# A perceiver block with a mixture of experts on one core: mixture stage by groups of 32 tokens, first stage with unpadded keys, weight loads in another order

## What was changed

In stage A the key weights lose their padding (two tiles of columns in place of four), and the scores against the void key come from 16 more columns of the value product (weights folded once, `wv1_void`) in place of four products by `void_k`. The loads are put in another order: round -1 waits for the keys' weights, then for a front set; the rest is waited for ahead of round 0; loads for stage C and of the relative bias go out between rounds 0 to 3. In stage B the selection works by four row groups of 32 tokens, f2 by 64x64 quadrants without the diagonal operand, and the return to tokens by four column groups of 32; banks, the order of the loops and the engines of some moves change, and the norms of the first two blocks are made in the chunk before. Stage C's set-up on VectorE moves behind its round -2.

```diff
+            load(wkv0[:, :, 0:INNER], halves(L0x["w_kv"])[:, :, 0:INNER], a_keys_loaded)
...
+            load(wkv0[:, :, INNER:2 * INNER], halves(L0x["w_kv"])[:, :, INNER:2 * INNER], a_front_loaded)
+            load(wq0[:, :, :], halves(L0x["w_q"]), a_front_loaded)
...
+            for r in range(4):
+                round_a(r)
+                if r == 0:
+                    load_c_weights()
+                else:
+                    if r == 1:
+                        store_rel()
+                    load_rel(range((r - 1) * SQ // 3, r * SQ // 3))
+            with sp.Fori(4, ROUNDS - 2) as r:
+                round_a(r)
...
-                    for qk, (bank, made) in enumerate(((q1_ps, q1_made), (k1_ps, k1_made))):
-                        products([(tile(t), lambda h, t=t: wqk_pad[:, h, qk, t].rearrange("p j c -> p (j c)"),
-                                   lambda h: xn1T[:, h, :]) for t in range(T)])(bank).then_inc(made.sem, 1)
+                    products([(tile(t), lambda h, t=t: wq_pad[:, h, t].rearrange("p j c -> p (j c)"),
+                               lambda h: xn1T[:, h, :]) for t in range(T)])(q1_ps).then_inc(q1_made.sem, 1)
+                    products([(tile(u), lambda h, u=u: wk1[:, h, u].rearrange("p j s c -> p (j s c)"),
+                               lambda h: xn1T[:, h, :]) for u in range(T // 2)])(k1_ps).then_inc(k1_made.sem, 1)
...
+                    fill(right, products([(slice(0, D), lambda h: xn1T[:, h, :], lambda h: wv1[:, h, :]),
+                                          (slice(D, D + H), lambda h: xn1T[:, h, :], lambda h: wv1_void[:, h, :])]), 1 if ahead else 0)
...
-                    for t in range(T):
-                        last = pe.matmul(void_ps, q1T[:, t, :], void_k[:, t].rearrange("p j t -> p (j t)"),
-                                         start=t == 0, stop=t == T - 1)
...
-            pe.wait_ge(c_small_loaded, 16 * (3 + J))
+            pe.wait_ge(consts_loaded, 64)
             pe.matmul(rel_ps, rel_bias_sb, bucket_sb, start=True, stop=True).then_inc(rel_made, 1)
             pe.wait_ge(rel_moved, 1)
-            pe.wait_ge(consts_loaded, 16)
+            pe.wait_ge(a_keys_loaded, 16)
+            round_a(-1, False, True, True)
             pe.wait_ge(a_weights_loaded, n_a_weights[0])
-            round_a(-1, False, True, True)
+            pe.wait_ge(a_setup, 4)
...
                 def select(i):
...
                     for h in range(DH):
-                        last = pe.matmul(sel_ps[:, h, :], xnb[:, i, h * P:(h + 1) * P],
-                                         perm[:, i % 2].rearrange("p g e -> p (g e)"), start=True, stop=True)
+                        for dh in range(2):
+                            half = slice(dh * 64, (dh + 1) * 64)
+                            for j in range(J):
+                                toks = slice(HS * j, HS * (j + 1))
+                                last = pe.matmul(sel_ps[half, j, h, :], xnb[toks, i, h * P + dh * 64:h * P + (dh + 1) * 64],
+                                                 perm[toks, i % 2].rearrange("p g e -> p (g e)"), start=True, stop=True)
...
-                    for half in range(2):
-                        for m in range(4):
-                            ep = 8 * q + 4 * half + m
-                            last = pe.matmul(banks[:, 2 + 2 * half + n % 2, 2 * m * G:2 * (m + 1) * G], f2[:, ep, h * P:(h + 1) * P],
-                                             diagonal[:, ep].rearrange("p e g -> p (e g)"), start=True, stop=True)
+                    for m in range(8):
+                        for e in range(2):
+                            rows = slice(e * F, (e + 1) * F)
+                            for dh in range(2):
+                                last = pe.matmul(banks[dh * 64:(dh + 1) * 64, 2 + 2 * e + n % 2, m * G:(m + 1) * G],
+                                                 f2[rows, 8 * q + m, h * P + dh * 64:h * P + (dh + 1) * 64],
+                                                 innerT[rows, 8 * q + m, :], start=True, stop=True)
...
                     for j in range(J):
-                        last = pe.matmul(banks[:, i % 2, 0:D], expertsT[:, i, j, :], inter[:, J * i + j, :],
-                                         start=j == 0, stop=j == J - 1)
+                        toks = slice(HS * j, HS * (j + 1))
+                        last = pe.matmul(banks[toks, 2 + i % 2, 0:D], expertsT[:, i, toks], inter[:, J * i + j, :], start=True, stop=True)
...
-                for e in range(2):
-                    dve.memset(diagonal[e * F:(e + 1) * F, :, 1 - e, :], 0.0)
```

More of the change, by code:

```diff
@@ L194, in perceiver_kernel @@
         bo1 = A("bo1", [D])
-        void_k = A("void_k", [T, J, T])
+        wv1_void = A("wv1_void", [DH, H])
+        void_k = A("void_k", [T // 2, 2, J, HD])
+        void_w = A("void_w", [T // 2, J, HD])
+        void1 = A("void1", [H])
+        trace_row = A("trace_row", [H])
+        tfac_row = A("tfac_row", [H])
+        qscale_row = A("qscale_row", [H])
         void_v = A("void_v", [D])
@@ L433, in perceiver_kernel @@
         inter = Bm("inter", [GP, D])
-        diagonal = inter[:, :, :].rearrange("p a b -> p (a b)")[:, 0:EP * 2 * G].rearrange("p (n e g) -> p n e g", e=2, g=G)
-        xb_res = xnbT[:, :, :, :].rearrange("p a h n -> p a (h n)")
-        xb_out = perm[:, :, 0:D // EX].rearrange("p a g e -> p a (g e)")
+        xb_res = Bm("xb_res", [2, D])
+        xb_out = Bm("xb_out", [2, D])
         b_mem.close()
@@ L571, in load_tokens, with load_a_context, load_a_x @@
                 sp.dma_start(x_in[:, :], x_rows[bass.ts(r, P), :]).then_inc(a_x_loaded.sem, 16)
+            def load_a_context(r):
+                sp.wait_ge(a_ctx_used.sem, a_ctx_used.at(r - 1, 1))
+                sp.dma_start(c_in[:, :, :], ctx_rows[bass.ts(r, CT * P), :].rearrange("(t p) d -> p t d", p=P))\
+                  .then_inc(a_ctx_loaded.sem, 16)
+            def load_a_x(r):
+                sp.wait_ge(a_x_copied.sem, a_x_copied.at(r - 1, 1))
+                sp.dma_start(x_in[:, :], x_rows[bass.ts(r, P), :]).then_inc(a_x_loaded.sem, 16)
+            load(rel_bias_sb, L1x["rel_bias"])
+            load(bucket_sb, consts["bucket_of_distance"])
+            load(gate0[:, :], L0x["gate"].partition_broadcast(P))
             load(ident[:, :], consts["ident"])
@@ L606, in _ @@
             rel_dram = nc.dram_tensor("rel_dram", (H, SPAN), F32, kind="Internal").ap()
[L607 to L612, removed]
@@ L626, in _ @@
[L626 to L633, removed]
@@ L634, in _ @@
[L634 to L648, removed]
+            load_a_x(1)
+            def load_c_weights():
+                for j in range(J):
+                    load(head_gate[:, j, :], L1a["head_bias"].rearrange("(t j) -> j t", j=J)[j].partition_broadcast(P),
+                         c_small_loaded, allow_slow_non_contiguous=True)
+                load(avg_inv[:, :], L1a["variance_ema"].partition_broadcast(P), c_small_loaded)
+                for h in range(DH):
+                    for t in range(T):
+                        tile_of = lambda w: halves(w)[:, h, t * J * HD:(t + 1) * J * HD].rearrange("p (j c) -> p j c", c=HD)
+                        load_c(wq2[:, h, t, :, HD * (t % 2):HD * (t % 2 + 1)], tile_of(L1x["wq"]))
+                        load_c(wk2[:, h, t // 2, :, t % 2, :], tile_of(L1x["wk"]))
+                for dst, src in ((wv2, L1x["wv"]), (wo2, L1x["wo"]), (w_iw, L1a["W_Iw"]), (wv3, L1a["W_v"]), (wgv3, L1a["W_gv"]),
+                                 (wgo3, L1a["W_go"]), (wo3, L1a["W_o"])):
+                    load_c(dst[:, :, :], halves(src))
+                for n, (wi, w) in enumerate(((L1a["W_Iq"], L1a["W_q"]), (L1a["W_Ik"], L1a["W_k"]))):
+                    load_c(w_index[:, :, n, :], halves(wi))
+                    load_c(w_qk3[:, :, n, :], halves(w))
+                load_c(gate_bias[:, :], L1a["gate_bias"].partition_broadcast(P))
+                for dst, name in ((rope_cos, "rope_cos"), (rope_sin, "rope_sin"), (causal, "causal"), (excluded, "excluded"),
+                                  (barred, "barred"), (n_barred, "n_barred"), (drop_below, "drop_below")):
+                    load_c(dst[:, :], consts[name])
@@ L651, in store_a, with store_rel, load_rel @@
+            def store_rel():
+                sp.wait_ge(rel_moved, 1)
+                sp.dma_start(rel_dram, rel_row_sb).then_inc(rel_stored, 16)
+                sp.wait_ge(rel_stored, 16)
+            def load_rel(queries):
+                for q in queries:
+                    for b in range(BPR):
+                        load_c(rel[b * SQ + q:b * SQ + q + 1, :, :],
+                               rel_dram[:, SQ - 1 - q:SQ - 1 - q + SK].rearrange("(a h) s -> a h s", a=1))
             def store_a(r):
@@ L659, in cross_values, with round_a @@
                     sp.dma_start(v1[(1 - b) * SQ:(2 - b) * SQ, b, :], v1[b * SQ:(b + 1) * SQ, b, :]).then_inc(v1_crossed.sem, 16)
-            with sp.Fori(0, ROUNDS - 2) as r:
+            def round_a(r):
```

(130 more changed lines are left out.)

256 lines of the change are left out of this document (116 added, 140 removed).

## What the kernel has to compute

```python
# layer 2: self-attention, 16 heads of 16; one extra "void" key and value for each head
q, k, v = to_heads(split(x @ w_qkv))
k = concatenate([k, void_k]); v = concatenate([v, void_v])
dots = einsum('bhid,bhjd->bhij', q, k) * 256 ** -0.5
temperature = maximum(1 + abs(attention_trace) * temperature_factor, 1)     # one for each head
attn = softmax(dots / temperature)
out = einsum('bhij,bhjd->bhid', attn, v) @ w_out + b_out

# layer 3: mixture of 16 * 4 = 64 experts; in each group of 16 tokens every expert takes the best token
logits = einsum('btd,des->btes', grouped, controller) + tie
perm = (logits == max(logits, over t))                                     # 0 or 1
sel = einsum('btd,btes->besd', grouped, perm)
inner = relu(einsum('besd,desf->besf', sel, f1) + bias)                    # 64 wide
inter = einsum('besf,esfd->besd', inner, f2)
out = einsum('besd,btes->btd', inter, perm)
```

## Baseline

| | before |
|---|---|
| time, median of 3 runs | 4072.2 us (4069.29 to 4073.89) |
| profiled execution: own time, span | 4070.59 us, 4068.8 us |
| busy share PE / DVE / ACT / POOL | 88% / 58% / 42% / 5% |
| stage B: first transposes of its first and last chunk and first of stage C (L1109, L1283), start | 2155.7 us, before 2472.4 us, 2546.8 us |
| first and last product with f1 (L1155, 4 chunks), start | 2200.2 us, 2492.5 us |
| stage A, 260 to 320 us: PE, DVE, ACT busy of 60 us | 58.9, 24.3, 23.4 us |
| stage B, 2240 to 2280 us: PE, DVE, ACT busy of 40 us; granted clock | 32.5, 22.0, 5.9 us; 0.87 |
| 2140 to 2160 us: PE busy of 20 us; granted clock | 7.1 us; 0.50 |
| 2160 to 2200 us: DMA share | 0.91 |

### Its profile

The page is one execution under the profiler, slowest core; times in us unless marked ns, Lnnn a source line. Parts: engine busy times, 40 slices in busy tenths (PEclk is TensorE's granted clock), DMA queues, the critical chain, the costliest instruction groups (busy, mean ns, idle before and its releaser), DMA issues.

```text
span 4068.8 us, 94692 instructions
## 1 busy us (share of the span) xinstructions
PE 3590.0 (88%) x35362; PEld 2421.5 (60%) x35362; DVE 2365.3 (58%) x6829; ACT 1720.6 (42%) x4613; POOL 219.4 (5%) x361
## 2 busy tenths in 40 slices
PE   3899999999999999999987887788888888888885
PEld 1566666666666666666655665556665666566653
DVE  0334344343443434434345555399989989998997
ACT  1334334343343433434332222455555555555552
POOL 0000000000000000000000000000100010001000
PEclk9999999999999999999998999899999999999996
DMA  4100000000000000000004111000000000000000
GB/s 105 28 17 10 18 10 17 17 10 18 10 17 17 10 18 10 17 17 10 17 6 101 35 41 42 24 24 18 19 21 23 18 19 21 23 18 19 21 12 7
DMA packets 118454, 92.22 MB, mean 23 GB/s; under 512 B 36176, under 2 KB 117376, under 8 KB 117632
## 3 DMA queue, kind: packets, MB, share of 16 engines
q1 hardware_dynamic: 118400, 91.50, 8.3%
HBM read 70.47 MB, written 12.60 MB: 20 GB/s over the span
## 4 chain that ended last, share of the span: by engine, by line
issue 88%; POOL 4%; PE 3%; DVE 2%; SPq 1%; ACT 1%; DMA 1%; POOLq 0%; DVEq 0%; ACTq 0%
PE banks L1219 1%; SPq L561 1%; POOL rstd L801 1%; POOL z_barred L843 1%; POOL match_w L835 1%; PE banks L1211 0%; POOL match_w L833 0%; DMA avg_inv<-in_L_attn_variance_ema 0%; POOL rstd L824 0%; POOL rstd L828 0%; PE banks L1128 0%; PE banks L1171 0%; PE banks L1197 0%; POOL b_rstd L817 0%; ACT probs L1746 0%
## 5 line engine op out<-in xcount | busy, mean ns | idle before, releaser
L901 PE MATMUL banks<-cT,wkv 128*128 128x512 f32 x1024 | 509.6, 620 | 10.0 <-ACT kT L1550 4.8
L901 PE MATMUL banks<-wkv,cT 128*128 128x512 f32 x1024 | 479.8, 601 | 16.4 <-ACT v L1550 15.0
L1576 ACT ACTIVATE probs<-banks,neg_max 128x256 f32<-128x256 f32 x512 | 237.3, 470 | 403.4 <-DVE neg_max L1973 403.4
L1550 ACT ACTIVATE v<-banks 128x512 f32<-128x512 f32 x256 | 152.8, 597 | 504.6 <-PE banks L901 504.6
L1980 DVE COPY probsT<-banks 128x512 f32<-128x512 f32 x256 | 177.0, 691 | 294.3 <-PE banks L959 294.3
L1746 ACT ACTIVATE probs<-probs,neg_max 128x256 f32<-128x256 f32 x512 | 253.4, 497 | 161.8 <-DVE neg_max L2250 160.0
L901 PEld LDWEIGHTS banks<-cT,wkv 128*128 128x128 f32 x1024 | 173.9, 189 | 227.7 <-issue 194.6
L901 PEld LDWEIGHTS banks<-wkv,cT 128*128 128x128 f32 x1024 | 182.0, 190 | 183.8 <-issue 154.5
L1973 DVE TENSOR_REDUCE neg_max<-banks 128x2 f32<-128x512 f32 x256 | 174.0, 690 | 150.7 <-PE banks L947 150.7
L1211 PE MATMUL banks<-ident,probs 128*128 128x128 f32 x1024 | 175.0, 311 | 93.6 <-ACT probs2T L1717 81.6
L1211 PEld LDWEIGHTS banks<-ident,probs 128*128 128x128 f32 x1024 | 129.5, 157 | 149.6 <-ACT probs2T L1717 99.9
(11 more groups left out here) (295 smaller groups left out, 6828.3 us busy)
## 6 DMA issues: line engine op xcount, KB each, us to landing
c_in<-in_ctx SPq DMA_DIRECT2D x32, 512.0 KB, 3.9
cc_in<-in_ctx SPq DMA_DIRECT2D x32, 512.0 KB, 3.8
f<-in_L_ffn_f SPq DMA_DIRECT2D x8, 1024.0 KB, 9.2
x_in<-in_x SPq DMA_DIRECT2D x32, 128.0 KB, 2.0
v<-v SPq DMA_DIRECT2D x64, 64.0 KB, 2.0
x_after_a<-x_out SPq DMA_DIRECT2D x32, 128.0 KB, 1.7
xb_in<-x_after_a SPq DMA_DIRECT2D x32, 128.0 KB, 2.0
xnbT<-x_after_a SPq DMA_DIRECT2D x32, 128.0 KB, 2.1
```

What stands on the lines that cost most here:

```text
L901: last = pe.matmul(bank[:, cols], lhs(h), rhs(h), start=h == 0, stop=h == DH - 1)
L1550: act.activation(dst, src, ACT.Copy, **how).then_inc(fill_moved.sem, 1)
L1576: last = act.activation(probs[:, i % 2, hh, :], s_ps[:, i % 2, hh, :], ACT.Exp, bias=neg_max[:, n:n + 1], accum_out=row_sum[:, n:n + 1])
```

## Expected

TensorE was taken to set stage A (58.9 of 60 us busy) and, with the chain through VectorE, stage B. Savings of 45 + 18 + 47 + 116 = 226 us gave 3846 us; predicted 3845 us, range 3785 to 3915.

## Timing with the edit

New time over old: 0.9494, so faster.

The changed kernel takes 3866.5 us (median of 4 runs, 3862.88 to 3867.43) against 4071.7 us before: a ratio of 0.9494, 95% interval 0.9478 to 0.9511, or 205 us less. The profiled execution took 3862.88 us, its span is 3861.0 us, 207.8 us shorter than the one before.

What follows compares the result with a forecast made beforehand.

Steps and rivals of the forecast that it cites:

- The start: Kernel start: TensorE's 60.3 us wait for small loads shrinks to a start near 15 us, so 45 us go.
- Round 0 and the set-up ahead of the last stage: Round 0's 10.4 us for the exchange of v and most of the 10.4 us ahead of stage C go: 18 us.
- The first stage's records: Stage A: fewer void, query and key products, less added columns, save 1.5 us a round, 47 us over 32 rounds.
- The mixture stage: Stage B: smaller tiles side by side and other savings give 32 us for each of three chunks, 20 us for the first: 116 us.
- selection: Stage B, each chunk: 17.0 us of selection falls to about 5 us if the small tiles run side by side.
- the products with the second expert weight f2: Stage B, each chunk: 14.6 us of f2 products falls to about 9 us if the small tiles run side by side.
- returns to the tokens: Stage B, each chunk: 14.3 us of returns falls to about 5 us if the small tiles run side by side.
- The first chunk's routing: Stage B, first chunk: must wait for 8 MB of expert weights whatever its routing does, so the chunk gains only 20 us.

## Review

### Why the prediction was right, and where a term was off

The forecast was 226 us less, added up from four places; the kernel gained 205 us (4071.7 to 3866.5 us). All the large causes held. The sum came closer than its terms did: the start and round 0 gave some 17 us more than counted, the set-up ahead of the last stage and the mixture stage 32 us less, and that these partly cancel is luck.

**The start** was put at 45 us: TensorE waited 60.3 us for the small loads at the end of the first queue, and was to start near 15 us. It started at 6.3 us, and the first scores of round 0 came 55.6 us earlier (109.2 to 53.6 us). The remaining weights did land while the first round ran; only waits of 3.5 us for a load into `wkv`, the weights of keys and values, and of 2.8 us for the folded void weights were left.

**Round 0 and the set-up ahead of the last stage** were put at 18 us together: 10.4 us that round 0 waits for an exchange, and most (7.6 us) of the 10.4 us that TensorE waits for VectorE's set-up ahead of the last stage. Round 0 gave more: with the padded keys and the void products put back, so that above all the order of loads and stores differs there, the first stage was still 16.3 us shorter than before. The 10.4 us went, and the round that had waited also no longer ran part of its time at a low clock (0.89 granted over 140 to 200 us before, 1.00 over 85 to 200 us after); that this is the other 6 us is an inference. What failed is the step that most of the wait ahead of the last stage would go. Behind it stood a second one, 7.5 us for the context's load, and VectorE's set-up now runs inside the last stage between two steps that need VectorE, where TensorE waits 2.4 us for it; wait and stage together became 4.6 us longer (1532.4 to 1537.0 us). With all but the mixture stage changed they also grew, by 3.4 us. The move of the work brought nothing. Not all of the growth need come from it: with the mixture stage alone changed, and the set-up where it was, wait and stage grew by 6.9 us, for a reason that was not looked for.

**The first stage's records** were put at 47 us: the padding of the key weights and the four products against the void key, priced by their busy time in two rounds. With these put back alone, the first stage grew by 45.1 us. Here TensorE has no slack (58.9 of 60 us busy), and a priced record is time.

**The mixture stage** was put at 116 us, 32 us for each of three chunks and 20 us for the first, and gave 95.8 us (26.8, 26.5, 24.9 and 17.6 us); this is the term that was mis-sized. The busy times of a chunk were foreseen well: selection 17.0 to 6.5 us (forecast 5), the products with the second expert weight f2 14.6 to 9.1 (forecast 9), returns to the tokens 14.3 to 5.4 (forecast 5). Tiles of 64 by 64 do run side by side here: 18 ns a record, against 57 ns for tiles of 64 rows by 128 columns with as many slots. The step from busy time to stretch (the time from the first product of one kind to the first of the next) is what failed, above all in f2:

- f2's stretch fell only from 15.8 to 14.4 us in the second chunk, and by 7.9 us in all four, where 5.6 us of each chunk were counted: 14 of the 20 us that are missing. Its 512 records of 18 ns come in bursts of about 126, and TensorE stands for 1.1 to 1.7 us between them. With half of the columns and half of the moves the stretch stayed at 14.2 us, in part at the low clock; without the low clock it would have been some 1.5 us shorter, by the bursts before the clock fell. With half of the records the stops went, but the records were three times as long, and the stretch was 15.4 us. The stops come with the loads of code: none in this stretch before, four packets of 16 KB after, two with half of the records. With the loop over the chunks written out on TensorE they stand at other records, at the same distance. That the supply of code causes them fits all of this; no run took the loads away. The Trainium skill, "TensorEngine Tiling (Array Packing)", section "PSUM Bottleneck", says that after such tiling the moves out of PSUM may become the limit; here they were not, since with half of the moves the stops stayed.
- At the end of the loop over the chunks TensorE stood for 3.5 us and waited for nothing that the trace shows. Before, it waited there some 2.8 us for the next norm; the norms made ahead removed that wait, and the stop took its place, with code now fetched again in each chunk (11 packets a chunk, none on that queue in the second and third chunk before). With the loop written out on TensorE the stretch there fell by 4.5 us in the second chunk, but the stage only from 284.9 to 282.2 us.
- The first chunk's routing fell only from 44.5 to 42.8 us. This was foreseen and cost only 2.4 us of the term: the forecast had the chunk wait for 8 MB of expert weights "whatever its routing does". In its detail it is the routing itself that waits, because the tokens' loads share the DMA with the expert weights (DMA share 0.95 in this stretch). Its chain of waits after shows them:

```profile
2038.94 4.73 DMA xb_in<-x_after_a
...
2048.88 7.35 DMA xb_in<-x_after_a
...
2058.32 10.72 DMA xb_in<-x_after_a
```

In a chunk without those weights the same loads land in 2.1 us.

**The clock** of the mixture stage fell with the change: the second chunk's routing had a granted clock of 0.87 before and 0.74 after. Within such a stretch it switches between two levels, 1.2 and 2.4 GHz (granted 0.50 and 1.00), and the routing's first transposes take 421 ns a record at the low level and 273 ns at the full one. After the second chunk the low level begins at about 2191 us, where TensorE has stood still for 3.5 us at the loop's end, and ends between 2203 and 2206 us, when TensorE has work again (busy 3.0 of 3 us from 2200 us on). That it sets the routing was a tempting theory, and its forecast of 22 to 25 us fell: with the loop written out the routing's clock rose to 0.86, and it still took 27.6 us. A chain through VectorE's norm and choice, with TensorE's own steps in it, sets it, as forecast. For f1 (the first expert product) and the returns the clock does cost something: f1, in which TensorE is busy throughout, took 8.9 us at 0.85 and 10.3 us at 0.72. The same code of the mixture stage took 284.9, 295.4 and 299.1 us in three kernels, the longer ones with f1 and returns at lower clocks, though for the longest of them the clock is only about half of the difference. The Trainium skill, "TensorE: Matmul & The Clock Gate", Part 1, says that the low level is the default and that activity lifts it; the traces agree, with 0.50 after the stop of 3.5 us and 1.00 in the rounds of the first stage, where TensorE is busy 58.9 of 60 us. Why the low level falls into one stretch in one kernel and into another elsewhere was not tried.

The main cause of the outcome is thus threefold and shown by its parts: the kernel with all but the mixture stage changed gains 116 us (55 us of it at the start, where TensorE no longer waits 60.3 us for small loads; fewer records in the first stage, put back alone, are 45.1 us), the kernel with the mixture stage alone changed 78 us (its smaller tiles cut the busy time of three products from 45.9 to 21.0 us a chunk), and both together 205 us.

### What to carry to other kernels

Smaller tiles bring down TensorE's busy time as the rows promise, but they multiply its instructions: look at the instruction queue and at waits put down to "issue" before you count the busy time as won, above all in a loop whose body grows. A wait that ends on work is only worth its length if nothing stands behind it and if the work finds a free place elsewhere. A stage in which TensorE is busy 98% of the time can be priced record by record.

### What the runs showed of the hardware that was not expected

A loop body of 632 product records a chunk ran with no packet on the queue that carries most of the code, in its second and third pass; one of 1216 records loaded 11 packets of 16 KB in each of these passes. Where records take 18 ns, a burst of about 126 products with their weight loads lasts 2.2 us and is followed by 1.1 to 1.7 us of standing still, four packets in 14.4 us; the reading is that a packet is used up faster than the next arrives. At 28 ns a record (64x64 tiles with half of the columns, at a granted clock of 0.50) 253 records came without a stop, and at 57 ns a record there was none.

Tiles of 64 rows by 128 columns brought no gain here, in float32: 57 ns for 64 streamed columns is the pace of the full 128x128 products before, 114 ns for 128 columns. Tiles of 64 by 64 took 18 ns for 64 columns.

A load of 128 KB that lands in 2.1 us alone took up to 10.7 us beside the loads of 1 MB of the expert weights.
